# Matmuls that nobody reads ahead of and in the first turns of an attention, and a second norm scaled by ScalarE

## The chip, the cores and the metric

The kernel runs on one core of one Trainium2 chip. The metric is the device time of one execution in microseconds (us), less is better. A core has five engines with a queue each: TensorE (PE), VectorE (DVE), ScalarE (ACT), GpSimd (POOL) and SyncE (SP, which here only issues DMAs). They run side by side and wait for each other with semaphores.

## What is computed

Four sequences of 256 tokens with 256 channels pass through two layers; `ctx` has 128 channels.

```python
x = x + mamba_mixer(ctx, z=layernorm(x))      # selective scan, gated by silu(z)
x = x + ffn(layernorm(x))                     # 8 experts, one per token, and a shared one
x = x + attention(layernorm(x), ctx, pos)     # 32 heads of 8 channels, rotary positions
x = x + low_rank_ffn(layernorm(x))            # 8 experts of rank 64, one per token
```

The change lies where the second line ends and the third begins:

```python
def layernorm(x):
    return (x - mean(x)) / sqrt(var(x) + 1e-5)
def attention(x, ctx, pos):
    q = rope(x @ Wq, pos); k, v = split(ctx @ Wkv); k = rope(k, pos)
    return softmax(q k^T / sqrt(8)) v @ Wout + bout
```

## The kernel before, in words

Everything lies in SBUF as tiles of 128 tokens; `x_tok` is the residual, eight tiles of 256 channels. NB = 4 batches of two tiles each are the unit of most steps. Each engine has one instruction stream, written out by hand in program order, so what stands first in a stream runs first; semaphores (`wait_ge`, `then_inc`) tie the streams. PSUM, `ps`, has eight banks of 512 float32 columns, and the code names the bank of each step.

The experts end with 15 tiles that SP and POOL scatter to memory and that come back as `routed`, four loads of one batch each (L423). Meanwhile PE makes the shared expert's output in four halves (`shared_down`, L702), and DVE adds each to `x_tok` (L1415, `shared_added`). Halves use banks 4 and 5 by turns, so half j waits for the add of half j-2.

Then comes the second norm. For each batch DVE waits for its rows (`gathered[b]`) and adds them (L1433), takes statistics (`batch_stats`, L1167 and L1170, then `ln_stats`); ScalarE makes the reciprocal standard deviation with a logarithm and an exponential (`norm_rstd`, L1028 and L1030, then `ln_rstd`); DVE normalises into `xn`, which lies in `delta` (`normalise`, L1301, then `xn_done`), one batch behind. PE turns the two tiles of a batch (`turn_xn`, L560), ScalarE copies them to `xnT`, which lies in `du` (L1036), PE makes the queries (`queries`, L715) and DVE rotates them (`rotate_queries`, L319 twice, L1424, L328) into `rot`. The first norm, ahead of the experts, uses the same helpers and is not changed.

The attention works on NG = 32 groups of four heads of a batch. POOL builds a group's stack of split queries and keys (`build_group`, L1647 to L1661); it begins once the first batch's queries are rotated, and from the fifth group on it needs all four. In turn i the engines work on several groups at once. PE: the rows of group i (`logit_rows`, L745, in two parts around the next stack) to find each query's maximum; the transposes of stack i+1 (`turn_stack`, L733); the columns of groups i-2 and i-3 (`logit_cols`, L766); the queries again with their shift (`turn_queries`, L756); the values of group i-3 (`values`, L780); `turn_values` of group i-4 (L788). DVE: two row maxima of 128x1024 (L1447), the shift that follows from them (L1458, L1463), and the division by the sums. ScalarE: two exponentials (L1103) and the copies of what PE turned (L1092, L1097, L1109). In the first turns, -1 to 3, only some of these parts exist, since the groups behind haven't begun. `run_turns` writes the first turns out, loops over the middle and writes out the last ones.

A float32 matmul shows as two records in the trace. The order of the second part of a turn's rows in turn 0 is tied to DVE: it waits until all four batches are rotated.

```python
if isinstance(i, int) and i == 0 and g == 2:
    pe.wait_ge(q_rotated, NB)
```

Of the kernel before, what the change touches and what calls it, by code (L numbers as in the profile page):

```python
# [14 lines left out]
ALU = mybir.AluOpType  # L15
ACT = mybir.ActivationFunctionType
# [3 lines left out]
NB, L, DM = 4, 256, 256  # L20
# [55 lines left out]
def build(nc, h, out):  # L76
    ctx = ExitStack()
    with ctx:
# [3 lines left out]
        def sem(name):  # L82
            return ctx.enter_context(nc.semaphore(name))
# [8 lines left out]
        x_tok = sb("x_tok", [P, NT, DM])  # L92
# [173 lines left out]
        x2_done = sem("x2_done")  # L266
# [6 lines left out]
        rows_done, max_done, shift_done = sem("rows_done"), sem("max_done"), sem("shift_done")  # L273
# [163 lines left out]
        def _(pe):  # L437
# [258 lines left out]

            for j in range(4):
                if j >= 2:
                    pe.wait_ge(shared_added, j - 1)
                for t in (2 * j, 2 * j + 1):  # L700
                    for ft in range(KT):
                        ins = mm(ps[:, 4 + j % 2, (t % 2) * DM:(t % 2 + 1) * DM], hidT[:, ft, t * P:(t + 1) * P],  # L702
                                 down_w[:, NE, ft, :], start=(ft == 0 and t % 2 == 0), stop=(ft == 1),
                                 skip_group_check=True)
                ins.then_inc(shared_down, 1)
            pe.wait_ge(shared_added, 4)
# [14 lines left out]
            for b in range(NB):  # L721
                if b + 1 < NB:
                    turn_xn(1, b + 1)
                queries(b)
# [26 lines left out]
            def turn_queries(i, k):  # L751

                pe.wait_ge(shift_done, i + 1)
                pe.wait_ge(turnedT_ready, min(i + 3, NG) if isinstance(i, int) else i + 3)
                for n in range(2):
                    ins = nc.tensor.transpose(ps[:, 0, n * P:(n + 1) * P],  # L756
                                              stack[:, k, n].rearrange("p g r -> p (g r)"), ident)
                ins.then_inc(query_turned, 1)
# [32 lines left out]
            def attention_turn(i, k, live):  # L791
# [8 lines left out]
                if live(1):  # L800
                    turn_stack(i + 1, (k + 1) % SLOTS)
                if live(-4):
                    turn_values(i - 4, k)
# [111 lines left out]
        def _(act):  # L915
# [165 lines left out]
            nc.scalar.preload_act_table_set("natural_log_exp_and_others")  # L1081
            for b in range(NB):
                norm_rstd(1, b)
                if b == 1:
                    copy_xnT(1, 0)
            for b in range(1, NB):
                copy_xnT(1, b)
# [73 lines left out]
        def _(dve):  # L1161
            own = Chain(dve, dve_own)
            vec = nc.vector
# [248 lines left out]
            for j in range(4):  # L1412
                dve.wait_ge(shared_down, j + 1)
                pair = x_tok[:, 2 * j:2 * j + 2, :].rearrange("p t d -> p (t d)")
                vec.tensor_tensor(pair, pair, ps[:, 4 + j % 2, :], ALU.add).then_inc(shared_added, 1)  # L1415

# [12 lines left out]

            for b in range(NB):  # L1430
                dve.wait_ge(gathered[b], 16)
                tiles = slice(2 * b, 2 * b + 2)
                vec.tensor_tensor(x_tok[:, tiles, :], x_tok[:, tiles, :], routed[:, tiles, :], ALU.add) \  # L1433
                   .then_inc(x2_done, 1)
                dve.wait_ge(x2_done, b + 1)
                batch_stats(b)
                if b >= 1:
                    normalise(1, b - 1)
            dve.wait_ge(k_rotated, NB)
            normalise(1, NB - 1)  # L1440
            rotate_queries(0)
            for b in range(1, NB):
                rotate_queries(b)
# [16 lines left out]
            def write_shift_lo(i, k):  # L1460
# [3 lines left out]
                                         op0=ALU.mult, op1=ALU.subtract).then_inc(shift_done, 1)  # L1464
# [277 lines left out]
```

## Time and profile before

| what | us |
|---|---|
| median of 3 unprofiled runs | 412.09 |
| lowest and highest of them | 411.49, 417.1 |
| the profiled execution, its own time | 416.41 |
| its span, from the first to the last instruction | 414.6 |
| PE busy | 368.2 (89%) |
| DVE busy | 288.1 (70%) |
| ACT busy | 245.6 (59%) |
| POOL busy | 202.8 (49%) |
| mean granted clock of PE, of full speed | 0.942 |

Rows, durations and starts come from the profiled execution, with its span as zero; the span is shorter than the time by what lies around it. Busy time says how long an engine had something in work, not whether the end waited for it; for that there is the chain that ended last, and for each instruction the idle time of its engine ahead of it with what ended that. The granted clock is given as a share of 2.4 GHz.

### The profile page before, as it was taken

Reading aid. Unit: us, or ns where it says so; the run is one execution under the profiler, and the core shown is the slowest. Engines: PE = TensorE matmul, PEld = TensorE weight load, DVE = VectorE, ACT = ScalarE, POOL = GpSimd, SP = SyncE. Lnnn points to the kernel's source line nnn. Section 1 sums busy time; section 2 is a strip of 40 time slices with the busy share of each in tenths; the row PEclk is TensorE's granted clock in tenths of the full one; section 3 lists DMA queues with packets and bytes.
Section 4 is the critical chain, followed back from the end, with each engine's and each line's share of the span. In section 5 each row is a group of like instructions: output and inputs, shape, how many; then the busy total and the mean of one; then the engine's idle time right before and its main releaser. Section 6 shows DMA issues by size and latency. Waiting matters only on the chain.

```text
span 414.6 us, 7122 instructions
## 1 busy us (share of the span) xinstructions
PE 368.2 (89%) x2252; PEld 215.6 (52%) x2252; DVE 288.1 (70%) x509; ACT 245.6 (59%) x455; POOL 202.8 (49%) x335
## 2 busy tenths in 40 slices
PE   6766879979989987999994989999999999789997
PEld 2134435545535333566663755655565555464577
DVE  4799999978998372343338886778887777235545
ACT  3769987997883421222221237888888888634111
POOL 0016879967891057787650475755555552300000
PEclk9877989989999989999998866999999999999999
DMA  7235757875410033321115000000000000000002
GB/s 199 82 108 185 231 183 252 254 233 177 119 59 0 0 113 104 63 65 51 51 45 197 0 0 2 2 2 2 0 0 0 0 0 2 0 2 0 2 26 77
DMA packets 21547, 29.93 MB, mean 72 GB/s; under 512 B 4202, under 2 KB 12050, under 8 KB 21522
## 3 DMA queue, kind: packets, MB, share of 16 engines
q1 hardware_dynamic: 20082, 25.68, 19.8%
q0 software_dynamic: 1440, 3.93, 3.4%
q8 instruction: 14, 0.23, 0.2%
q14 instruction: 11, 0.09, 0.1%
HBM read 25.41 MB, written 4.19 MB: 71 GB/s over the span
## 4 chain that ended last, share of the span: by engine, by line
PE 62%; DVE 11%; POOL 11%; issue 9%; ACT 6%; DMA 1%; POOLq 0%; SPq 0%; ACTq 0%; DVEq 0%
PE ps L780 8%; PE ps L659 6%; POOL rot L1577 5%; PE ps L745 5%; POOL read L1577 5%; PE ps L733 4%; PE ps L766 4%; PE ps L756 3%; PE ps L613 3%; PE ps L868 3%; PE ps L892 3%; PE ps L677 3%; DVE stats L1167 2%; PE ps L576 2%; PE ps L702 2%
## 5 line engine op out<-in xcount | busy, mean ns | idle before, releaser
L1447 DVE TENSOR_REDUCE row_max<-ps 128x4 f32<-128x1024 f32 x64 | 78.0, 1221 | 22.6 <-PE ps L745 22.6
L1255 DVE TENSOR_TENSOR_SCAN state<-decay,ps 128x1024 f32<-128x1024 f32 x21 | 47.5, 2275 | 5.0 <-PE ps L498 4.4
L745 PE MATMUL ps<-turnedT 24*128 24x256 f32 x256 | 41.3, 366 | 1.6 <-DVE row_max L1447 0.7
L766 PE MATMUL ps<-queryT,turnedT 26*128 26x256 f32 x256 | 33.3, 336 | 4.4 <-ACT drive L1103 1.3
L983 ACT ACTIVATE gate_z<-rot,b_cols 128x256 f32<-128x256 f32 x84 | 35.6, 496 | 2.5 <-PE ps L498 2.5
L498 PE MATMUL ps<-consts,gate_z 128*128 128x128 f32 x168 | 23.9, 289 | 14.2 <-DVE state L1255 8.0
L1103 ACT ACTIVATE state<-ps 128x1024 f32<-128x1024 f32 x32 | 32.8, 1025 | 4.9 <-PE ps L766 3.7
L1103 ACT ACTIVATE drive<-ps 128x1024 f32<-128x1024 f32 x32 | 32.8, 1025 | 4.5 <-PE ps L766 3.5
L498 PEld LDWEIGHTS ps<-consts,gate_z 128*128 128x128 f32 x168 | 20.3, 149 | 26.1 <-ACT gate_z L983 16.0
L745 PEld LDWEIGHTS ps<-turnedT 24*128 24x128 f32 x256 | 22.3, 193 | 20.7 <-issue 9.8
L510 PE MATMUL ps<-read,consts 128*128 128x512 f32 x64 | 31.2, 611 | 1.2 <-POOL read L1577 1.2
L1577 POOL TENSOR_TENSOR read<-state,c_rows 128x1024 f32<-128x1024 f32 x11 | 26.0, 2363 | 12.1 <-DVE state L1255 12.1
L1665 POOL COPY gu_w<-c_rows 128x64 f32 (+1 forms) x32 | 7.6, 238 | 48.4 <-PE ps L780 48.4
L510 PE MATMUL ps<-rot,consts 128*128 128x512 f32 x64 | 30.5, 610 | 0.7 <-POOL rot L1577 0.7
L966 ACT ACTIVATE decay<-delta,neg_a 128x510 f32<-128x510 f32 x44 | 29.1, 709 | 3.1 <-DVE state L1255 2.6
L1395 DVE TENSOR_TENSOR ctxT<-ps,ctxT 128x256 f32<-128x256 f32 x15 | 6.4, 425 | 29.9 <-ACT ctxT L1069 29.9
L766 PEld LDWEIGHTS ps<-queryT,turnedT 26*128 26x128 f32 x256 | 20.4, 191 | 10.9 <-issue 7.8
L1577 POOL TENSOR_TENSOR rot<-state,c_rows 128x1024 f32<-128x1024 f32 x10 | 23.6, 2360 | 4.6 <-DVE state L1255 4.6
L1092 ACT CAST turnedT<-ps 128x512 fp32r<-128x512 f32 x32 | 18.6, 581 | 8.2 <-PE ps L733 8.2
L1255 DVE TENSOR_TENSOR_SCAN drive<-xdbl,ps 128x1024 f32<-128x1024 f32 x10 | 22.8, 2276 | 1.0 <-ACT xdbl L966 0.5
L733 PE MATMUL ps<-consts,gu_w 128*128 128x128 f32 x128 | 22.7, 304 | 0.0
L1609 POOL DMA_INDIRECT routed_rows<-du,to_row x15 | 14.8, 989 | 12.3 <-DVE du L1401 10.4
(227 smaller groups left out, 833.3 us busy)
## 6 DMA issues: line engine op xcount, KB each, us to landing
c_rows<-bc_saved_rows SPq DMA_DIRECT2D x32, 256.0 KB, 4.0
gu_w<-in_gu_w SPq DMA_DIRECT2D x9, 512.0 KB, 4.9
drive<-bc_saved_rows SPq DMA_DIRECT2D x11, 256.0 KB, 4.8
down_w<-in_down_w SPq DMA_DIRECT2D x9, 256.0 KB, 5.5
x_tok<-in_x SPq DMA_DIRECT2D x1, 1024.0 KB, 6.2
scaled_rows<-decay SPq DMA_DIRECT2D x4, 256.0 KB, 2.3
read<-routed_rows SPq DMA_DIRECT2D x4, 256.0 KB, 3.9
out<-x_tok SPq DMA_DIRECT2D x8, 128.0 KB, 1.7
```

The costliest lines, as they stand in the source:

```text
L498: ins = nc.tensor.transpose(drive_ps[i % 2][:, et * HALF + t * P:et * HALF + (t + 1) * P], scaled_duT[turn % 2][:, t, et * P:(et + 1) * P] ...
L510: ins = mm(y_ps[:, et, :], ident, by_channel_tile(product_of[i % PRODUCTS])[:, et, :], start=False, stop=last, skip_group_check=True)
L733: ins = nc.tensor.transpose(ps[:, 0, n * P:(n + 1) * P], stack[:, k, n].rearrange("p g r -> p (g r)"), ident)
L745: ins = mm(ps[:, ROW_BANKS[g], j * L:(j + 1) * L], rowsT[rows_of(g, SPLIT), k, j * P:(j + 1) * P], keysT[rows_of(g, SPLIT), k, :], start=T ...
L766: ins = mm(ps[:, 4 + g % 2, j * L:(j + 1) * L], keysT[rows_of(g, SPLIT + 2), k, j * P:(j + 1) * P], queryT[k % 2][rows_of(g, SPLIT + 2), : ...
L780: ins = mm(ps[rows_of(g, ROWS), 1, 0:L], v_ones[:, k % 2, j, g, :], prob[k % 2][:, g, j * L:(j + 1) * L], start=(j == 0), stop=(j == 1), t ...
L966: nc.scalar.activation(by_channel_tile(decay_of[i % DECAYS])[:, et, :].rearrange("p (b l) -> p b l", b=2)[:, :, 1:], delta[:, et, c * HALF ...
L983: ins = nc.scalar.activation(scaled_duT[turn % 2][:, t, :], duT[:, 4 * c + t, :], ACT.Identity, scale=b_cols[:, 4 * c + t, n:n + 1])
L1103: nc.scalar.activation(prob[k % 2][:, 2 * pair:2 * pair + 2, :], ps[:, 4:6, :], ACT.Exp, scale=HD ** -0.5).then_inc(exp_done, 1)
L1255: vec.tensor_tensor_scan(into, decay_of[i % DECAYS], drive_ps[i % 2], 0.0, ALU.mult, ALU.add) \
L1447: vec.tensor_reduce(row_max[:, k % 2, :, 2 * pair:2 * pair + 2].rearrange("p j g -> p g j"), ps[:, ROW_BANKS[2 * pair]:ROW_BANKS[2 * pair] ...
L1577: pl.tensor_tensor(by_channel_tile(product_of[i % PRODUCTS]), by_channel_tile(state_of[i % STATES]), for_both(c_row_of[i % C_ROWS]), ALU.m ...
```

## The change

There are four parts.

1. `keep_busy(n, bank)` issues n matmuls of 128x512, identity by `kv_w`, into a bank whose contents nobody reads afterwards. Four stand behind the shared expert, three behind the first transposes of the norm, one each behind the queries of batches 0 and 1 (all bank 3), and in the attention 1, 2, 2 and 1 in the turns -1, 0, 1 and 2 (bank 1), between the next stack's transposes and the second part of the rows.
2. The order of transposes and queries on PE differs a little: `queries(2)` now stands ahead of `turn_xn(1, 3)`.
3. In the second norm DVE no longer normalises. It writes the product of minus mean and rstd into `shift` (`write_shift`), and ScalarE computes `rstd * x + shift` (`normalise`). ScalarE's copies of the turned tiles stand one behind each batch's scaling. The third norm is as before.
4. On DVE the first routed add and its statistics stand ahead of the fourth shared add; the shift of a batch is written behind the next batch's routed add (for batch 0 ahead of it).

The old semaphore `shift_done` of the attention is now called `shift_lo`.

```diff
+            def keep_busy(n, bank):
+
+                for _ in range(n):
+                    mm(ps[:, bank, :], ident, kv_w[:], start=True, stop=True)
+
...
+            keep_busy(4, 3)
             pe.wait_ge(shared_added, 4)
...
             turn_xn(1, 0)
-            for b in range(NB):
-                if b + 1 < NB:
-                    turn_xn(1, b + 1)
-                queries(b)
+            keep_busy(3, 3)
+            turn_xn(1, 1)
+            queries(0)
+            keep_busy(1, 3)
+            turn_xn(1, 2)
+            queries(1)
+            keep_busy(1, 3)
+            queries(2)
+            turn_xn(1, 3)
+            queries(3)
...
                 if live(1):
                     turn_stack(i + 1, (k + 1) % SLOTS)
+                if isinstance(i, int) and -1 <= i < 3:
+                    keep_busy((1, 2, 2, 1)[i + 1], 1)
...
+            def normalise(r, b):
+                act.wait_ge(shift_done, b + 1)
+                for t in (2 * b, 2 * b + 1):
+                    ins = nc.scalar.activation(xn[:, t, :], x_tok[:, t, :], ACT.Identity, bias=shift[:, t:t + 1],
+                                               scale=rstd[:, t:t + 1])
+                ins.then_inc(xn_done, 1)
+
+            norm_rstd(1, 0)
             for b in range(NB):
-                norm_rstd(1, b)
-                if b == 1:
-                    copy_xnT(1, 0)
-            for b in range(1, NB):
+                normalise(1, b)
+                if b + 1 < NB:
+                    norm_rstd(1, b + 1)
                 copy_xnT(1, b)
...
+            for j in range(NB - 1):
+                add_shared(j)
             for b in range(NB):
-                dve.wait_ge(gathered[b], 16)
...
+                add_routed(b)
+                if b >= 2:
+                    write_shift(b - 1)
                 batch_stats(b)
-                if b >= 1:
-                    normalise(1, b - 1)
+                if b == 0:
+                    add_shared(NB - 1)
+                    write_shift(0)
+            write_shift(NB - 1)
             dve.wait_ge(k_rotated, NB)
-            normalise(1, NB - 1)
-            rotate_queries(0)
-            for b in range(1, NB):
+            for b in range(NB):
                 rotate_queries(b)
```

PE's order from the shared expert's output (`ps<-down_w,drive`) to the queries (`ps<-q_w,du`), before; `ps<-consts,delta` are the transposes of the norm:

```order
L702 MATMUL ps<-down_w,drive 128x256 x16
L560 MATMUL ps<-consts,delta 128x128 x8
L715 MATMUL ps<-q_w,du 128x256 x4
L560 MATMUL ps<-consts,delta 128x128 x4
L715 MATMUL ps<-q_w,du 128x256 x4
L560 MATMUL ps<-consts,delta 128x128 x4
L715 MATMUL ps<-q_w,du 128x256 x8
L733 MATMUL ps<-consts,gu_w 128x128 x4
```

And now, where `ps<-kv_w,consts` is the filler, the shared expert's output is L707, the queries L721 and the first stack L745:

```order
L707 MATMUL ps<-down_w,drive 128x256 x16
L700 MATMUL ps<-kv_w,consts 128x512 x4
L560 MATMUL ps<-consts,delta 128x128 x4
L700 MATMUL ps<-kv_w,consts 128x512 x3
L560 MATMUL ps<-consts,delta 128x128 x4
L721 MATMUL ps<-q_w,du 128x256 x4
L700 MATMUL ps<-kv_w,consts 128x512
L560 MATMUL ps<-consts,delta 128x128 x4
L721 MATMUL ps<-q_w,du 128x256 x4
L700 MATMUL ps<-kv_w,consts 128x512
L721 MATMUL ps<-q_w,du 128x256 x4
L560 MATMUL ps<-consts,delta 128x128 x4
```

Seven matmuls stand ahead of the second batch's transposes, and two more among the queries.

PE's order in the first turns, before; L733 turns a stack, L745 makes rows, L756 turns the queries:

```order
L733 MATMUL ps<-consts,gu_w 128x128 x4
L745 MATMUL ps<-turnedT 128x256 x4
L733 MATMUL ps<-consts,gu_w 128x128 x4
L745 MATMUL ps<-turnedT 128x256 x8
L733 MATMUL ps<-consts,gu_w 128x128 x4
L745 MATMUL ps<-turnedT 128x256 x4
L756 MATMUL ps<-consts,gu_w 128x128 x2
```

And now, with L745 for the stack, L757 for the rows and L768 for the queries:

```order
L745 MATMUL ps<-consts,gu_w 128x128 x4
L700 MATMUL ps<-kv_w,consts 128x512
L757 MATMUL ps<-turnedT 128x256 x4
L745 MATMUL ps<-consts,gu_w 128x128 x4
L700 MATMUL ps<-kv_w,consts 128x512 x2
L757 MATMUL ps<-turnedT 128x256 x8
L745 MATMUL ps<-consts,gu_w 128x128 x4
L700 MATMUL ps<-kv_w,consts 128x512 x2
L757 MATMUL ps<-turnedT 128x256 x4
L768 MATMUL ps<-consts,gu_w 128x128 x2
```

Each filler stands ahead of the rows that DVE's next maximum reads.

DVE's order in the second norm, before; L1415 adds a shared half, L1433 a routed pair, L1301 normalises:

```order
L1415 TENSOR_TENSOR x_tok<-x_tok,ps 128x512 x4
L1433 TENSOR_TENSOR x_tok<-x_tok,read 128x512
L1167 BN_STATS stats<-x_tok 128x6 x2
L1170 BN_AGGR mean_var<-stats 128x2 x2
L1433 TENSOR_TENSOR x_tok<-x_tok,read 128x512
L1167 BN_STATS stats<-x_tok 128x6 x2
L1170 BN_AGGR mean_var<-stats 128x2 x2
L1301 TENSOR_SCALAR delta<-x_tok,mean_var,rstd 128x256 x2
```

And now, with L1438 for the shared half, L1444 for the routed pair and L1449 for the shift:

```order
L1438 TENSOR_TENSOR x_tok<-x_tok,ps 128x512 x3
L1444 TENSOR_TENSOR x_tok<-x_tok,read 128x512
L1189 BN_STATS stats<-x_tok 128x6 x2
L1192 BN_AGGR mean_var<-stats 128x2 x2
L1438 TENSOR_TENSOR x_tok<-x_tok,ps 128x512
L1449 SCALAR_TENSOR_TENSOR shift<-mean_var,rstd 128x2
L1444 TENSOR_TENSOR x_tok<-x_tok,read 128x512
L1189 BN_STATS stats<-x_tok 128x6 x2
L1192 BN_AGGR mean_var<-stats 128x2 x2
```

The first routed pair moved ahead of one of the four shared halves, and the normalising instructions are gone from DVE.

## Rows read from the trace of the kernel before

**Rows 1.** The page: the chain by engine (section 4), and the maxima (section 5).

```profile
PE 62%; DVE 11%; POOL 11%; issue 9%; ACT 6%; DMA 1%; POOLq 0%; SPq 0%; ACTq 0%; DVEq 0%
...
L1447 DVE TENSOR_REDUCE row_max<-ps 128x4 f32<-128x1024 f32 x64 | 78.0, 1221 | 22.6 <-PE ps L745 22.6
```

**Rows 2.** Busy time by stretches: PE, PEld, DVE, ACT, POOL, clock, DMA share, GB/s.

```profile
224.00:226.00 2.00, 0.98 (x4) 0.61 (x4) 1.93 (x6) 0.75 (x3) 0.00 (x0) 0.69 0.18 63
...
232.00:233.00 1.00, 1.00 (x6) 0.87 (x6) 0.96 (x3) 0.59 (x1) 0.00 (x0) 1.00 0.00 0
...
240.00:242.00 2.00, 1.23 (x10) 0.92 (x11) 2.00 (x2) 0.43 (x1) 1.84 (x8) 0.96 0.00 0
242.00:244.00 2.00, 1.72 (x9) 1.10 (x8) 1.97 (x5) 0.59 (x1) 0.44 (x2) 0.50 0.00 0
...
300.00:350.00 50.00, 48.35 (x560) 29.34 (x549) 40.18 (x85) 43.69 (x71) 25.30 (x92) 1.00 0.00 0
```

**Rows 3.** The timeline, 219 to 225 us: start, us, engine, line; idle time in brackets.

```profile
219.87 0.69 DVE L1415 TENSOR_TENSOR x_tok<-x_tok,ps 128x512 f32<-128x512 f32 x1 [1.04 <-PE ps L702]
...
222.26 0.30 ACT L1028 ACTIVATE ln_var<-mean_var,eps_col 128x2 f32<-128x2 f32 x1 [9.30 <-DVE mean_var L1170]
...
223.79 0.70 DVE L1301 TENSOR_SCALAR delta<-x_tok,mean_var,rstd 128x256 f32<-128x256 f32 x2
...
224.64 0.98 PE L560 MATMUL ps<-consts,delta 128*128 128x128 f32 x4 [4.81 <-DVE delta L1301]
```

**Rows 4.** Prices: loads of L423; two forms on ScalarE; 128x512 matmuls, half and full clock.

```profile
L423 SPq DMA_DIRECT2D read<-routed_rows x4: 359/466/470, 216.2 to 217.7; - x4
...
DMA to landing us min/median/max: 2.7/3.9/5.1
...
L983 ACT ACTIVATE gate_z<-rot,b_cols 128x256 f32<-128x256 f32 x84 | 35.6, 496 | 2.5 <-PE ps L498 2.5
...
L1021 ACT ACTIVATE gate_z<-x_tok,shift,rstd 128x256 f32<-128x256 f32 x8 | 4.0, 588 | 0.0
...
23.30 3.68 PE L475 MATMUL ps<-u,diag_d 128*128 128x512 f32 x4
...
390.45 1.72 PE ps L868 x4
```

**Rows 5.** The chain that ended last, in order of time: start, us, what.

```profile
231.99 1.74 PE ps L715 x8
...
239.30 0.69 DVE rot L328
...
243.73 0.69 PE ps L756 x2
...
248.87 1.04 PE ps L733 x4
...
251.49 1.89 PE ps L780 x16
...
256.43 1.02 PE ps L780 x16
257.89 0.59 PE ps L733 x4
...
261.48 0.59 PE ps L733 x4
```

**Rows 6.** The timeline, the start of queries' rotations, of the turns, and stack 5.

```profile
231.41 0.43 DVE L319 TENSOR_TENSOR u<-ps,sin_neg 128x256 f32<-128x256 f32 x1 [1.54 <-PE ps L715]
...
237.45 0.60 PE L733 MATMUL ps<-consts,gu_w 128*128 128x128 f32 x4
...
241.27 0.50 PE L745 MATMUL ps<-turnedT 24*128 24x256 f32 x4 [0.73 <-DVE row_max L1447]
...
241.70 1.02 PE L733 MATMUL ps<-consts,gu_w 128*128 128x128 f32 x4
...
254.04 1.11 PE L733 MATMUL ps<-consts,gu_w 128*128 128x128 f32 x4
```

More of the change, by code:

```diff
@@ L265, in build @@
         gathered = [sem(f"gathered{b}") for b in range(NB)]
-        x2_done = sem("x2_done")
+        shift_done = sem("shift_done")
         att_w_loaded, last_w_loaded = sem("att_w_loaded"), sem("last_w_loaded")
@@ L272, in build @@
         stack_turned, turnedT_ready = sem("stack_turned"), sem("turnedT_ready")
-        rows_done, max_done, shift_done = sem("rows_done"), sem("max_done"), sem("shift_done")
+        rows_done, max_done, shift_lo = sem("rows_done"), sem("max_done"), sem("shift_lo")
         query_turned, queryT_ready = sem("query_turned"), sem("queryT_ready")
@@ L751, in turn_queries @@
             def turn_queries(i, k):
-                pe.wait_ge(shift_done, i + 1)
+                pe.wait_ge(shift_lo, i + 1)
                 pe.wait_ge(turnedT_ready, min(i + 3, NG) if isinstance(i, int) else i + 3)
@@ L1411, in _, with add_shared @@
             copy_yo(NS - 1)
-            for j in range(4):
+            def add_shared(j):
                 dve.wait_ge(shared_down, j + 1)
@@ L1415, in _, with add_routed, write_shift @@
                 vec.tensor_tensor(pair, pair, ps[:, 4 + j % 2, :], ALU.add).then_inc(shared_added, 1)
+            def add_routed(b):
+                dve.wait_ge(shared_added, b + 1)
+                dve.wait_ge(gathered[b], 16)
+                tiles = slice(2 * b, 2 * b + 2)
+                own.then_wait(vec.tensor_tensor(x_tok[:, tiles, :], x_tok[:, tiles, :], routed[:, tiles, :], ALU.add))
+            def write_shift(b):
+                dve.wait_ge(ln_rstd, NB + b + 1)
+                vec.scalar_tensor_tensor(out=shift[:, 2 * b:2 * b + 2], in0=mean_var[:, 2 * b:2 * b + 2, 0],
+                                         scalar=-1.0, in1=rstd[:, 2 * b:2 * b + 2], op0=ALU.mult, op1=ALU.mult) \
+                   .then_inc(shift_done, 1)
             q_ps = banks(4, 4).rearrange("p (t d) -> p t d", d=DM)
@@ L1428, in rotate_queries @@
                 add_rotated(vec, q_cos, swapped, 0, b).then_inc(q_rotated, 1)
+            for j in range(NB - 1):
+                add_shared(j)
             for b in range(NB):
-                dve.wait_ge(gathered[b], 16)
[L1432 to L1435, printed above, removed]
+                add_routed(b)
+                if b >= 2:
+                    write_shift(b - 1)
                 batch_stats(b)
-                if b >= 1:
-                    normalise(1, b - 1)
+                if b == 0:
+                    add_shared(NB - 1)
+                    write_shift(0)
+            write_shift(NB - 1)
             dve.wait_ge(k_rotated, NB)
-            normalise(1, NB - 1)
-            rotate_queries(0)
-            for b in range(1, NB):
+            for b in range(NB):
                 rotate_queries(b)
@@ L1463, in write_shift_lo @@
                 vec.scalar_tensor_tensor(out=lo.bitcast(F32R), in0=row_max[:, k % 2], scalar=-1.0, in1=hi,
-                                         op0=ALU.mult, op1=ALU.subtract).then_inc(shift_done, 1)
+                                         op0=ALU.mult, op1=ALU.subtract).then_inc(shift_lo, 1)
             heads = ps[:, 1, L:2 * L].rearrange("p (j g r) -> p j g r", j=2, g=G)
```

## The prediction

> **What bounds the kernel now.** I read the page first: the chain that ended last is 62% TensorE (PE) [rows 1], so a change worth much would have to shorten PE's path. The clock by stretches comes next [rows 2]. The reader is to see four things there. PE sat idle for 4.81 us until 224.64 [rows 3], and the clock averages 0.69 over 224 to 226; it is back at 1.00 at 232. It falls a second time at about 241.9 (0.96 over 240 to 242, 0.50 after that) and is full from 300 to 350; the warm value matmuls of [rows 5] put its return before 256.4. In the stretch before that second fall, 240 to 242, PE was busy for 1.23 of 2 us, so it was no long pause that came ahead of it. TensorE has two levels, 1.2 and 2.4 GHz, and 0.50 is the lower.
>
> What the lower level costs shows in one group at both levels: sixteen records of the value matmuls take 1.89 us at 251.5 and 1.02 us at 256.4; four transposes take 1.11 us at 254.0 and 0.59 us at 257.9 [rows 5, 6]. In the second cold stretch PE is busy nearly without a break (1.72 of the first 2 us [rows 2], and then one piece of PE behind another in the chain [rows 5]), so that stretch is on the path. In the first one it isn't: there PE makes the queries, DVE turns each of the four batches at about 2.15 us (from 231.41 to 239.99 for four, the last instruction being 0.69 us from 239.30), and PE has to wait for the last one [rows 5, 6].
>
> **The second norm.** Before, DVE adds the last shared half at 219.87, adds the first routed pair, takes its statistics, ScalarE starts on rstd at 222.26 (0.30 us for the logarithm, and the exponential behind it), and DVE normalises only at 223.79, behind the second pair's add and statistics; PE's first transposes start at 224.64 [rows 3]. After, DVE's first routed add stands ahead of the last shared add. It can start when the third shared add is over (218.8) and its rows have landed: the quickest of the four loads takes 2.7 us from an issue at 216.2, so 218.9 [rows 4]. Everything of that pair is then 1.5 us earlier: statistics by 220.7, rstd by 221.3. The displaced last shared add (0.69 us) runs beside ScalarE's logarithm and exponential; then DVE writes the shift (some 0.2 us, less than the 0.30 us of ScalarE's logarithm of that size [rows 3]) and ScalarE scales two tiles. This form on ScalarE (128x256, scale and bias per row) isn't in the trace with Identity and a bias from SBUF; the nearest rows are 496 ns (Identity, scale only) and 588 ns (same operands, Silu) [rows 4]. I take 0.55 us, two of them 1.1: normalised at about 222.7, 1.7 us earlier than before. Bounds: 0.4 us less or 0.5 us more; neither matters, since PE is then occupied until 223.2 by filler, below. What DVE gives up, four times 0.70 us, it can't use: it will wait for PE's queries.
>
> **The fillers.** A filler is a 128x512 matmul in float32. Two of that size take 1.72 us at full clock, so 0.86 us each; at half clock two take 3.68 us, so 1.84 [rows 4]. The order of PE has nine in front of the attention (4, 3, 1, 1) and six in its first turns (1, 2, 2, 1): fifteen, 12.9 us of PE time at full clock. The question for each is whether PE was waiting there.
>
> Ahead of the attention I walk PE at full clock. The four: 219.8 to 223.25; before, PE stood idle to 224.64, so these are free. Transposes of batch 0 (0.6) to 223.9. The three: to 226.4. ScalarE has meanwhile copied batch 0 (0.59), scaled batch 1 and is ready at 226.0, so only 0.4 us of these isn't cover. Then transposes 0.6, queries 1.74 (their eight records at full clock [rows 5]), so the first queries are ready at 228.8 instead of 231.4. Filler .86, transposes .6, queries 1.74, filler .86, queries 1.74, transposes .6, copy of batch 3 by ScalarE with its handoffs .85, queries 1.74: sum 9.0, end at 237.7. Before, the queries ended at about the same time (the transposes of stack 0, next on PE, began at 237.45 [rows 6]), at a mixture of both levels. DVE's last rotation starts with them, 237.75, and ends at 239.9, as before at 239.99. **This part is worth nothing by itself**; the fillers eat what the norm and the clock give back.
>
> In the first turns. Before: the transposes of stack 0 at 237.45, rows of turn 0 in two parts, the first part of turn 1's rows at 241.27, stack 2 at 241.70 [rows 6]; shift 0 is turned at 243.73 [rows 5]. After: stack 0 to 238.3, filler to 239.15, rows to 239.65, stack 1 to 240.25, two fillers to 241.95, second part of the rows to 242.45, later than turn 1's rows before. This is where the fillers are on the path: DVE's maxima take 1.22 us each [rows 1] and now stand behind them. Second maximum of turn 0 242.6 to 243.8, first of turn 1 to 245.0, shift written 245.35. On PE: rows of turn 1 to 242.9, stack 2 to 243.5, two fillers to 245.2, rows to 245.7, queries turned to 246.1: 1.7 us later than the 244.42 at which before's were done. From here full clock pays: rows to 246.5, stack 3 to 247.1, filler to 247.95, rows and columns to 248.45, then DVE's maximum and shift hold the queries of turn 1 until 249.1, turn 3 goes to 252.95, and stack 5 is turned from 253.5. Before it began at 254.04 and took 1.11 us rather than 0.59, and the turn_values behind it was cold too. From stack 6 on, turns take 3.59 us (257.89 to 261.48) [rows 5] in both. So I book 0.5 us at stack 5 and 0.3 us for its cold rest: **0.8 us off**. In other words: stack 2 comes 1.2 us late (242.9 against 241.70), and from stack 2 to stack 5 it takes 10.6 us instead of 12.34, 1.7 less with three fillers in it.
>
> Two sides of that. I have the five fillers of turns 0 to 2 (4.3 us) cost 2.5 us: 1.2 ahead of stack 2, and 1.3 of the 2.6 behind it, where DVE holds PE for the other half. If they cost all 4.3, the sum is 1.0 us slower than before; if they cost nothing, 3.3 us faster.
>
> The sum: 414.6 - 0.8 = 413.8 us of span. The profiled execution took 416.41 us, 1.8 more than its span, so it would take 415.6. The median of the unprofiled runs is 412.09; the same 0.8 off gives **411.3**. That the profiled one is 4.3 us above the median can mean that other executions have less cold time than this trace, and then less is to be won: a reason for the upper side.
>
> **A rule against a row.** The second fall at 241.9 came with PE's longest wait in the 3 us before it at 0.73 us [rows 6]. The Trainium skill (TensorE: Matmul & The Clock Gate, section HAM oscillation) lays the fall to pauses between bursts of matmuls. By that rule the second stretch would not have been cold and the six fillers in the turns would be pure cost, some 2.5 us slower; the row disagrees, and I go by the row: the fall can't be tied to pauses alone.
>
> **Rivals.**
> *The clock falls all the same, behind the last filler.* The fall at 241.9 came while PE was working [rows 2], so it can come again, and turns 3 and 4 have no filler. Place: 249 to 256 us. Price: from the transposes of one stack to those of the next it is 3.59 us warm and 5.17 us cold (248.87 to 254.04 [rows 5, 6]), so 1.6 us a turn, two turns 3.2. With -0.8: 2.4 us slower than before, 414.5. It decides from half such a turn on (0.8 us). Against it: from 300 to 350 full turns with the same instructions keep the clock at full [rows 2].
> *The fillers fit into the waits.* DVE's two maxima and the two writes hold each early turn to about 2.9 us whatever PE does, so some filler I put on the path may lie beside them (row of the maxima [rows 1]). Then up to the whole 3.3 us stays, 408.8; I write 408.5, since executions whose second stretch is longer than this trace's would gain more.
> *The second norm's new handoffs become the bound.* Rstd goes from ScalarE to DVE to ScalarE before each scaling, and the copy of the transposes waits behind the scaling in ScalarE's queue. If each batch takes 1 us more than I walk, PE's queries end up to 2 us later and DVE's rotations with them: 413. Against it: ScalarE was idle 9.3 us ahead of its first logarithm here [rows 3].
> *Cold already in the queries.* Fillers at 1.84 us instead of 0.86, four or five of them: +4 to 5 us: 416.
>
> **How the numbers follow.** Forecast 0.42; fillers that fit 0.27; a fall behind them 0.17; handoffs 0.09; cold in the queries 0.05. 2% is 8.2 us, about what a measurement of this kernel can tell from no change. Faster by that much would need 403.8, more than the whole cold time of the attention gives back: 0.03. Slower by it would need 420.4: 0.03. Range 406.5 to 415.5.
>
> **What would show it.** Right: clock 1.00 from 224 to 256; PE's first norm transposes near 223.3; the first queries ready near 228.8 and the last near 237.7; the second part of the first rows near 242; stack 5 near 253.5; turns of 3.6 us after. Wrong: a cold stretch between 240 and 256 in spite of the fillers; DVE waiting for the shift; the last rotation ending much before or after 239.9.

## The result, and the profile after

| | before | changed |
|---|---|---|
| median of 20 runs of each, one chip | 414.94 us | 411.83 us |
| lowest and highest of them | 410.83, 418.98 | 408.41, 414.98 |
| ratio, with its 95% interval | | 0.994 (0.9913 to 0.9967) |
| a second time, 12 runs beside 23 of before | 414.71 us | 411.93 us, 0.9932 (0.9901 to 0.9963) |
| profiled execution: span | 414.6 us | 409.4 us |
| mean granted clock of the profiled execution | 0.942 | 0.979 |

The changed kernel is faster by about 2.5 to 3 us, 0.6 to 0.7%. With more runs, the kernel before has a median of 414.9 rather than the 412.09 of three runs. Each execution also reports its clock: the mean is 0.948 over 35 runs of before and 0.974 over 12 of the changed kernel. The ratios leave out executions that took over 1.5% more than the fastest of their kernel.

From the page of the changed kernel: its span, the busy time, the clock row and the chain by engine.

```profile
span 409.4 us, 7192 instructions
...
PE 366.9 (90%) x2282; PEld 213.6 (52%) x2282; DVE 286.3 (70%) x505; ACT 248.9 (61%) x463; POOL 202.3 (49%) x335
...
PEclk9986999989999998999999999999999999999999
...
PE 63%; POOL 11%; issue 9%; DVE 9%; ACT 6%; DMA 1%; SPq 0%; POOLq 0%; ACTq 0%; DVEq 0%
```

The clock row has a 9 in every slice from the seventeenth on, so through all of the attention. By stretches, the changed kernel in the places of [rows 2] (the columns are those of [rows 2]):

```profile
224.00:226.00 2.00, 2.00 (x12) 1.76 (x11) 0.92 (x5) 1.28 (x3) 0.00 (x0) 1.00 0.00 0
...
242.00:244.00 2.00, 1.88 (x15) 1.32 (x16) 1.87 (x4) 0.38 (x2) 1.02 (x4) 1.00 0.00 0
...
254.00:256.00 2.00, 1.87 (x20) 1.33 (x16) 1.92 (x6) 1.75 (x4) 1.92 (x4) 1.00 0.00 0
300.00:350.00 50.00, 47.95 (x556) 29.10 (x552) 40.13 (x85) 43.25 (x70) 23.48 (x86) 1.00 0.00 0
```

Full clock throughout, and PE busy all the time from 224 to 226, where it had been waiting. (This execution is 2.03 us ahead of the other here, as worked out below; its PE is busy all the time from 220 to 224 too.) The last of those rows answers to the steady turns of [rows 2] and is nearly the same. The timeline of the changed kernel, from the end of the shared expert's output to the first turns:

```profile
217.63 3.60 PE L700 MATMUL ps<-kv_w,consts 128*128 128x512 f32 x8
...
218.77 0.65 DVE L1438 TENSOR_TENSOR x_tok<-x_tok,ps 128x512 f32<-128x512 f32 x1
218.89 0.30 ACT L1042 ACTIVATE ln_var<-mean_var,eps_col 128x2 f32<-128x2 f32 x1 [7.96 <-DVE mean_var L1192]
...
219.65 1.09 ACT L1100 ACTIVATE delta<-x_tok,shift,rstd 128x256 f32<-128x256 f32 x2 [0.23 <-DVE shift L1449]
...
221.07 0.60 PE L560 MATMUL ps<-consts,delta 128*128 128x128 f32 x4
...
221.50 2.74 PE L700 MATMUL ps<-kv_w,consts 128*128 128x512 f32 x6
...
226.82 0.43 DVE L319 TENSOR_TENSOR u<-ps,sin_neg 128x256 f32<-128x256 f32 x1
...
234.96 0.60 PE L745 MATMUL ps<-consts,gu_w 128*128 128x128 f32 x4
...
235.40 1.02 PE L700 MATMUL ps<-kv_w,consts 128*128 128x512 f32 x2
...
239.09 0.51 PE L757 MATMUL ps<-turnedT 24*128 24x256 f32 x8
...
239.63 2.36 DVE L1483 TENSOR_REDUCE row_max<-ps 128x4 f32<-128x1024 f32 x2 [1.20 <-PE ps L757]
...
240.03 1.88 PE L700 MATMUL ps<-kv_w,consts 128*128 128x512 f32 x4
...
250.39 0.66 PE L745 MATMUL ps<-consts,gu_w 128*128 128x128 f32 x4
...
253.98 0.66 PE L745 MATMUL ps<-consts,gu_w 128*128 128x128 f32 x4
```

The displaced shared add is at 218.77; ScalarE's logarithm starts 0.12 us behind it and its two scalings take 1.09 us, as 0.55 each had been booked. To compare it with [rows 3], times must be counted from one point, since this execution reached it 2.03 us earlier (210.73 us against 212.76, in code that the change doesn't touch). I take the first output matmul of the shared expert as zero:

| us from there | before | changed |
|---|---|---|
| first transposes of the norm | 11.88 | 10.34 |
| first rotation on DVE | 18.65 | 16.09 |
| end of the last rotation | 27.23 | 26.57 |
| transposes of stack 0 | 24.69 | 24.23 |
| of stack 2 | 28.94 | 28.80 |
| of stack 5 | 41.28 | 39.66 |
| of stack 7 | 48.65 | 46.84 |
| from stack 7 to the end | 153.19 | 151.83 |

So the 5.2 us between the two spans are 2.0 of chance ahead of the change, 1.8 in its region, and 1.4 behind it. Before has one trace, with a mean clock of 0.942 against 0.948 over its runs, so these are the differences of two executions and not of two averages. The last term lies in the last turns of the attention. Before had a third cold stretch there; L780 are value matmuls, which take 1.09 us at full clock in the turns around it:

```profile
361.01 1.74 PE L780 MATMUL ps<-drive,gu_w 128*32 128x256 f32 x16
```

```profile
360.00:362.00 2.00, 1.42 (x16) 0.94 (x20) 0.19 (x1) 1.32 (x2) 2.00 (x1) 0.83 0.00 0
362.00:363.00 1.00, 1.00 (x10) 0.32 (x3) 0.00 (x0) 0.33 (x2) 0.00 (x0) 0.50 0.00 0
363.00:364.00 1.00, 1.00 (x6) 1.00 (x5) 0.00 (x0) 0.35 (x2) 0.00 (x0) 0.50 0.00 0
```

The columns are those of [rows 2]; the clock is 0.83, 0.50, 0.50. In the changed kernel the same place is warm:

```profile
358.00:362.00 4.00, 3.15 (x38) 1.85 (x30) 0.43 (x2) 2.83 (x5) 0.31 (x1) 1.00 0.02 4
362.00:366.00 4.00, 4.00 (x22) 3.14 (x18) 1.71 (x6) 0.37 (x1) 0.00 (x0) 1.00 0.00 0
```

### The profile page after: what moved, and what is told of

The parts are those of the page before. It is cut to its first block, busy times and chain, and to the rows that moved or that the text cites. A ratio compares the mean times of both kernels' runs of the same rounds, so it can differ in the third digit from the quotient of the medians.

```text
span 409.4 us, 7192 instructions
## 1 busy us (share of the span) xinstructions
PE 366.9 (90%) x2282; PEld 213.6 (52%) x2282; DVE 286.3 (70%) x505; ACT 248.9 (61%) x463; POOL 202.3 (49%) x335
## 4 chain that ended last, share of the span: by engine, by line
PE 63%; POOL 11%; issue 9%; DVE 9%; ACT 6%; DMA 1%; SPq 0%; POOLq 0%; ACTq 0%; DVEq 0%
PE ps L792 8%; PE ps L659 7%; POOL rot L1613 6%; PE ps L757 5%; POOL read L1613 5%; PE ps L745 4%; PE ps L778 4%; PE ps L700 3%; PE ps L768 3%; PE ps L882 3%; PE ps L906 3%; PE ps L677 3%; PE ps L613 3%; PE ps L721 2%; PE ps L576 2%
## 5 line engine op out<-in xcount | busy, mean ns | idle before, releaser
L757 PE MATMUL ps<-turnedT 24*128 24x256 f32 x256 | 39.6, 352 | 0.0
L778 PE MATMUL ps<-queryT,turnedT 26*128 26x256 f32 x256 | 32.1, 326 | 5.3 <-ACT drive L1125 2.1
L510 PE MATMUL ps<-read,consts 128*128 128x512 f32 x64 | 32.3, 628 | 1.2 <-POOL read L1613 1.2
L757 PEld LDWEIGHTS ps<-turnedT 24*128 24x128 f32 x256 | 20.9, 182 | 19.7 <-issue 10.0
L778 PEld LDWEIGHTS ps<-queryT,turnedT 26*128 26x128 f32 x256 | 19.5, 183 | 11.9 <-issue 8.4
L1083 ACT ACTIVATE ctxT<-ps 128x256 f32<-128x256 f32 x15 | 5.7, 383 | 26.7 <-PE ps L659 26.7
L745 PE MATMUL ps<-consts,gu_w 128*128 128x128 f32 x128 | 20.9, 286 | 0.1
```

The costliest lines, as they stand in the source:

```text
L510: ins = mm(y_ps[:, et, :], ident, by_channel_tile(product_of[i % PRODUCTS])[:, et, :], start=False, stop=last, skip_group_check=True)
L745: ins = nc.tensor.transpose(ps[:, 0, n * P:(n + 1) * P], stack[:, k, n].rearrange("p g r -> p (g r)"), ident)
L757: ins = mm(ps[:, ROW_BANKS[g], j * L:(j + 1) * L], rowsT[rows_of(g, SPLIT), k, j * P:(j + 1) * P], keysT[rows_of(g, SPLIT), k, :], start=T ...
L778: ins = mm(ps[:, 4 + g % 2, j * L:(j + 1) * L], keysT[rows_of(g, SPLIT + 2), k, j * P:(j + 1) * P], queryT[k % 2][rows_of(g, SPLIT + 2), : ...
```

## The experiments

Executions of one kernel differ by several us, and their times fall as their mean clock rises (correlation -0.89 over 35 runs of before). So three things stand beside each other for each run: the ratio of times, the distance from the first shared matmul to stack 7, and the distance on to the end, which is good to 0.1 us. Each row's distances come from its one trace.

| kernel | runs | ratio to before, 95% | mean clock | to stack 7 | to the end |
|---|---|---|---|---|---|
| before | 20 to 35 | 1 | 0.948 | 48.65 | 153.19 |
| changed | 20 | 0.994 (0.9913 to 0.9967) | 0.976 | 46.84 | 151.83 |
| changed again | 12 | 0.9932 (0.9901 to 0.9963) | 0.974 | 46.89 | 151.85 |
| no fillers in the turns | 12 | 0.997 (0.9933 to 1.0008) | 0.957 | 48.00 | 153.20 |
| no fillers in front | 12 | 0.9959 (0.9922 to 0.9997) | 0.964 | 48.22 | 151.95 |
| norm alone | 12 | 0.9971 (0.9936 to 1.0006) | 0.953 | 46.56 | 151.61 |
| norm alone again | 12 | 0.9992 (0.9952 to 1.0033) | 0.952 | 48.08 | 153.19 |
| fillers alone | 12 | 0.9995 (0.9953 to 1.0038) | 0.970 | 49.82 | 151.89 |
| adds interleaved, DVE normalises | 12 | 0.9964 (0.9931 to 0.9997) | 0.953 | 48.05 | 153.24 |
| fillers of one row | 4 | 1.0292 (1.0228 to 1.0357) | 0.934 | 60.03 | 151.85 |
| six in front, six in the turns | 6 | 0.9883 (0.9826 to 0.994) | 0.972 | 46.13 | 151.85 |
| the same again | 12 | 0.9952 (0.9914 to 0.999) | 0.966 | 45.75 | 151.95 |
| six in front, turns 1, 1, 2, 1, 1 | 6 | 0.9888 (0.9825 to 0.9951) | 0.977 | 44.53 | 151.68 |
| six in front, turns 0, 1, 1, 1 | 6 | 0.9876 (0.9812 to 0.994) | 0.972 | 43.62 | 151.72 |

### The turns' fillers taken out

```diff
                 if live(1):
                     turn_stack(i + 1, (k + 1) % SLOTS)
-                if isinstance(i, int) and -1 <= i < 3:
-                    keep_busy((1, 2, 2, 1)[i + 1], 1)
```

> The changed kernel without the six fillers in the attention's turns; the nine ahead of it stay. If the clock in the turns is what pays (theory A): full clock to about 240 us, then a cold stretch of 10 to 14 us in the first turns as before the change; stack 0 as in the changed kernel, stack 5 some 1.5 to 2 us later than there; time 0 to 0.5 us under the kernel before. If the second norm alone pays and the fillers do nothing (theory B): 2.5 us under it, as the changed kernel. If the turn fillers cost more than the clock gives back (theory C): under the changed kernel, 3 us or more under before.

The clock is full to about 239.6 us and cold for some 14 us behind that. Stack 0 comes at 24.24, as in the changed kernel, and stack 5 at 40.63, 1.0 us later, where theory A had 1.5 to 2. The ratio, 0.997, is 1.2 us under before, between theory A's 0 to 0.5 and theory B's 2.5, and its interval holds both; theory C's 3 us lies outside. Both late cold stretches are back, the one in the last turns too (153.20). Up to stack 2 this kernel is the changed one without fillers in the turns, at full clock: it turns stack 2 at 28.29, 0.5 us earlier than the changed kernel, and stack 3 at 31.66, 0.9 us earlier though it is cold by then. So much at least did the turns' fillers cost on the way.

### The front fillers taken out

```diff
-            keep_busy(4, 3)
...
-            keep_busy(3, 3)
...
-            keep_busy(1, 3)
...
-            keep_busy(1, 3)
```

> The changed kernel without the nine fillers ahead of the attention; the six in the turns stay. Theory A: a cold stretch somewhere in 224 to 232 as before, but PE's first norm transposes at 222.8 instead of 224.64 (counted as in the trace of before), DVE's first rotation 1 to 2.5 us earlier than before, its last one the same 1 to 2.5 us earlier, and warm turns: 2.5 to 4 us under before. Theory B: 2.5 us under it. If the front fillers are needed for the turns' clock (theory D): a cold stretch in the turns too, and 0 to 1 us under before.

A cold stretch of some 7 us lies in the queries, as before. The first transposes are at 9.96, yet the last rotation ends at 26.69, no earlier than in the changed kernel (26.57): PE's queries at half clock take what the fillers took. Theory A had the last rotation 1 to 2.5 us earlier than before's 27.23; it came 0.5 earlier. A cold stretch of some 3.5 us then stood in turns 3 and 4 in spite of the turns' fillers. All theories' times are inside the interval; theory A's 2.5 to 4 us is at its edge.

### No fillers: the norm alone

Both edits above together.

> The changed kernel with no fillers at all: the new second norm and the new order of adds. Theory A: both cold stretches as before; DVE's first rotation 1.2 to 2.5 us earlier, the attention starts as much earlier and runs as cold as before; 1 to 2 us under before, and 0.5 to 1.5 us above the changed kernel. Theory B: equal to the changed kernel, 2.5 us under. If the fillers alone pay (theory E): equal to before.

> The norm alone once more, no fillers. So far it stands at 0.997 of before and the changed kernel at 0.993 to 0.994, intervals that overlap. Theory B (fillers worth nothing net): 0.994. Theory A (norm about 1.3 us, fillers about 1.2 us on top of it): 0.997 again, mean clock 0.953, and a distance to stack 7 that depends on where the cold stretches fall in this execution: 46.6 to 48.1, the first such trace having been one of the short ones.

The first trace said theory B: it reached stack 7 at 46.56, earlier than the changed kernel. The second, of the same kernel, says 48.08. The clock makes the difference. The first trace of the norm alone, by stretches:

```profile
226.00:230.00 4.00, 4.00 (x22) 3.51 (x22) 3.09 (x8) 1.81 (x5) 0.75 (x3) 1.00 0.00 0
238.00:240.00 2.00, 1.08 (x9) 0.69 (x9) 1.97 (x5) 0.59 (x1) 0.01 (x1) 0.92 0.00 0
240.00:242.00 2.00, 2.00 (x10) 1.35 (x10) 1.62 (x2) 0.37 (x1) 1.18 (x5) 0.50 0.04 8
242.00:246.00 4.00, 3.96 (x26) 2.33 (x24) 3.18 (x6) 2.85 (x4) 3.59 (x10) 0.50 0.00 0
246.00:250.00 4.00, 4.00 (x35) 2.14 (x34) 1.54 (x4) 2.29 (x5) 0.38 (x2) 0.51 0.00 0
250.00:254.00 4.00, 3.86 (x49) 2.43 (x44) 3.09 (x7) 3.31 (x6) 3.27 (x9) 1.00 0.01 2
```

And the second one, which had reached the shared matmuls 1.6 us earlier:

```profile
226.00:230.00 4.00, 4.00 (x19) 3.54 (x18) 3.07 (x7) 1.57 (x3) 1.25 (x5) 0.86 0.00 0
238.00:240.00 2.00, 1.96 (x10) 1.26 (x9) 1.89 (x5) 0.59 (x1) 0.00 (x0) 0.50 0.00 0
240.00:242.00 2.00, 2.00 (x10) 1.21 (x8) 1.79 (x2) 0.37 (x1) 1.40 (x6) 0.50 0.00 0
242.00:246.00 4.00, 3.96 (x27) 2.55 (x28) 3.15 (x7) 3.05 (x5) 3.37 (x10) 0.50 0.01 4
246.00:250.00 4.00, 4.00 (x35) 1.99 (x36) 1.35 (x2) 2.09 (x4) 0.60 (x2) 0.50 0.00 0
250.00:254.00 4.00, 3.93 (x44) 2.74 (x45) 3.25 (x7) 3.48 (x6) 3.16 (x9) 0.87 0.01 2
```

In the first, 226 to 230 is at full clock and the cold stretch of the turns lasts some 10 us; in the second the queries are partly cold, the turns' stretch lasts some 14 us, and the one in the last turns is there as well. One trace of a kernel that goes cold isn't enough to compare it. Over 24 runs the norm alone lies 1.1 us under before (0.9971 and 0.9992); the changed kernel, over 32 runs, 2.9 us (mean of the runs against the mean of before's beside them). About 1.9 us (0.7 to 3.1 at 95%) is thus the fillers'.

### The fillers alone

The kernel before, with the fifteen fillers and PE's order of queries from the change, and nothing of the norm.

> The kernel before with all fifteen fillers and PE's new order of queries, but the old norm (normalised on DVE, adds not interleaved). Theory A: PE waits about 1.4 us between the first four fillers and the first norm transposes, everything behind is about 1.4 us later than in the changed kernel, clock full throughout: about 1 us under before. Theory B: equal to before or 1 us above it. Theory E: 2.5 us under, as the changed kernel.

Worth nothing that could be measured: 0.9995 (0.9953 to 1.0038). The clock is good (0.970), so this isn't for want of clock. Four fillers end at about 221.5 us, and then PE waits for DVE:

```profile
222.97 0.63 PE L560 MATMUL ps<-consts,delta 128*128 128x128 f32 x4 [1.38 <-DVE delta L1315]
...
223.44 2.74 PE L700 MATMUL ps<-kv_w,consts 128*128 128x512 f32 x6
```

Everything is 1.5 us behind the changed kernel from here (first transposes 11.88 against 10.34), and the fillers that follow find PE already late: stack 2 stands at 30.38, 1.4 us behind before's 28.94, and a cold stretch of some 3.5 us still falls in turns 3 and 4. It reaches stack 7 1.2 us later than before and takes 1.3 us less from there to the end. So the two parts of the change are worth more together than one by one. The reading that fits the traces: the fillers take PE time in the queries that only the earlier norm provides. My theory A had 1 us for this kernel.

### One row instead of 128

```diff
-                    mm(ps[:, bank, :], ident, kv_w[:], start=True, stop=True)
+                    mm(ps[:, bank, :], ident[0:1, :], kv_w[0:1, :], start=True, stop=True)
```

> The changed kernel with fillers that use one row of the identity and of the weights instead of 128: as long and at the same places, so all queues are the same, with next to no work in the array. If the fillers act by the clock (theory A): the clock falls as it did before, the fillers take up to 1.7 us instead of 0.86, and the distance to stack 7 is 3 us or more above the changed kernel's 46.84. If they act in another way, or if one row is enough for the clock: full clock or the same distance as the changed kernel.

The sharpest result: 12 us slower than before, with stack 5 at 51.01 where the changed kernel has 39.66. The order of every queue is as in the changed kernel, and PE is as busy. At full clock the first four fillers show 3.70 us, where 128 rows show 3.60 (217.63 in the trace of the changed kernel):

```profile
220.12 3.70 PE L700 MATMUL ps<-kv_w,consts 1*128 1x512 f32 x8
```

In the turns some of the thin fillers ran side by side with rows of the attention (a filler from 254.54, rows from 254.55), so PE's work isn't quite the same there. The difference that all stretches share is the clock:

```profile
226.00:228.00 2.00, 2.00 (x4) 0.66 (x2) 1.07 (x5) 0.40 (x3) 0.00 (x0) 0.50 0.00 0
...
242.00:246.00 4.00, 4.00 (x26) 2.52 (x25) 3.18 (x5) 1.17 (x2) 1.43 (x6) 0.97 0.02 4
...
250.00:252.00 2.00, 2.00 (x3) 0.33 (x1) 0.00 (x0) 0.00 (x0) 0.00 (x0) 0.50 0.00 0
...
254.00:258.00 4.00, 4.00 (x17) 1.96 (x15) 2.21 (x4) 1.50 (x2) 2.45 (x6) 0.50 0.00 0
258.00:262.00 4.00, 4.00 (x30) 2.52 (x32) 2.79 (x5) 2.98 (x6) 1.42 (x6) 0.50 0.00 0
262.00:266.00 4.00, 4.00 (x38) 2.43 (x30) 1.63 (x6) 2.25 (x5) 2.33 (x6) 0.50 0.01 2
```

And its fillers as a group (line, engine, operation, shape, count, then busy time and mean ns of one record):

```profile
L700 PE MATMUL ps<-kv_w,consts 1*128 1x512 f32 x30 | 20.0, 796 | 0.0
```

PE is busy for all of these stretches. The clock fell at about 245.8 with PE busy for the whole 4 us around it (0.97 over 242 to 246) and stayed at 0.50 for some 24 us; the fillers averaged 796 ns a record, 1.6 us each, some of them at full clock and some at half. So what the changed kernel's fillers do, they do by the clock, and a PE that is busy isn't yet a PE that keeps it.

### The norm with DVE's scaling

No fillers; adds interleaved as in the change; DVE normalises each batch behind the next one's routed add (batch 0 ahead of it), ScalarE only makes rstd. PE's new order of queries stays.

```diff
             norm_rstd(1, 0)
             for b in range(NB):
-                normalise(1, b)
                 if b + 1 < NB:
                     norm_rstd(1, b + 1)
...
                 add_routed(b)
                 if b >= 2:
-                    write_shift(b - 1)
+                    normalise(1, b - 1)
                 batch_stats(b)
                 if b == 0:
                     add_shared(NB - 1)
-                    write_shift(0)
-            write_shift(NB - 1)
+                    normalise(1, 0)
+            normalise(1, NB - 1)
```

> No fillers; the adds interleaved as in the changed kernel, but DVE normalises as before the change (no shift, no scaling on ScalarE). If the gain of the norm part comes from the early routed add: first norm transposes at 9.2 to 9.6 us from the first shared matmul (before 11.88, norm alone 9.90), distance to stack 7 within 0.5 us of the norm alone (46.56). If it comes from ScalarE's scaling, which takes 2.8 us off DVE: first transposes early too, but batches 1 to 3 late, DVE's rotations begin 1 us later or more, and the distance is 47.5 to 48.6.

The first transposes come at 9.49 and the last rotation ends at 26.73; the norm alone had 9.90 and 10.18, and 25.38 and 26.76 in its two traces. With the cold stretches in the same places (153.24 and 153.19 to the end) the two kernels reach stack 7 at 48.05 and 48.08. Who scales makes no difference here that these runs could show, so what the norm part gives comes with the early routed add. PE's new order of queries is in both kernels and was not taken out by itself.

### Fewer fillers in front, and moved ones in the turns

```diff
             turn_xn(1, 0)
-            keep_busy(3, 3)
+            keep_busy(2, 3)
             turn_xn(1, 1)
             queries(0)
-            keep_busy(1, 3)
             turn_xn(1, 2)
             queries(1)
-            keep_busy(1, 3)
             queries(2)
```

> The changed kernel with six fillers ahead of the attention (four in the idle time behind the shared output, two behind the first transposes, none among the queries) and the six in the turns as they are. If the fillers among the queries hold up the last rotation (theory B's cost): last rotation 1 to 1.7 us earlier than in the changed kernel (26.6 from the first shared matmul), and if the clock holds in the turns, distance to stack 7 of 45.2 to 45.8 and 1 us under the changed kernel. If those fillers are needed for the clock (theory D): a cold stretch in the turns and 47.5 to 48.5, as without any front filler (48.22).

> Six fillers ahead of the attention and none among the queries, as f1_front_42, which had 6 undisturbed executions from 406 to 417 us. If its gain is real (the fillers among the queries hold up the last rotation): 0.988 to 0.991 of before, last rotation near 24.4, distance to stack 7 44.7 (turns warm) to 46.2 (a short cold stretch in turns 3 and 4). If it was chance: 0.993 to 0.995.

The last rotation ended at 24.40 and 24.33, 2.2 us before the changed kernel's, more than expected. So the three fillers taken out, one behind the first transposes and two among the queries, did hold up the attention. The clock held through the queries and the first turns without them; a cold stretch of some 3.5 us came in turns 3 and 4 in both traces. Stack 7 is reached 0.7 to 1.1 us earlier than in the changed kernel; the times (0.9883, then 0.9952) don't settle whether it is faster.

```diff
-                if isinstance(i, int) and -1 <= i < 3:
-                    keep_busy((1, 2, 2, 1)[i + 1], 1)
+                if isinstance(i, int) and -1 <= i < 4:
+                    keep_busy((1, 1, 2, 1, 1)[i + 1], 1)
```

> As f1, with the turns' fillers moved: one instead of two in turn 0, where DVE waited 1.20 us behind them, and one more in turn 3, where PE waited for ScalarE and the clock fell in the trace of f1. If the moved filler was on the path and the clock holds: distance to stack 7 0.8 us under a warm f1, so 43.9 to 44.5, 0.986 of before. If the added one costs what the other gives: 44.7. If the clock still falls in turns 3 and 4: 45.5 or more.

The clock held, and stack 7 is turned at 44.53, at the upper edge of what was expected. The last version keeps three in the turns:

```diff
-                    keep_busy((1, 2, 2, 1)[i + 1], 1)
+                    keep_busy((0, 1, 1, 1)[i + 1], 1)
```

> As f1, with three fillers in the turns (0, 1, 1, 1) instead of six. If half the filler keeps the clock: distance to stack 7 43.5 to 44.2 and 0.986 of before. If not: a cold stretch of 7 us or more in the turns, distance 46 to 47.2, and 0.991 to 0.995.

The shortest distance of all, with a ratio of 0.9876 (0.9812 to 0.994): 43.62 to stack 7, 3.2 us before the changed kernel. Its trace at the point where the changed kernel's DVE had waited 1.20 us, and the clock of its queries and first turns:

```profile
233.94 1.02 PE L700 MATMUL ps<-kv_w,consts 128*128 128x512 f32 x2
234.90 0.98 PE L755 MATMUL ps<-turnedT 24*128 24x256 f32 x8
...
235.44 2.36 DVE L1481 TENSOR_REDUCE row_max<-ps 128x4 f32<-128x1024 f32 x2 [0.22 <-PE ps L755]
...
238.00 2.35 DVE L1481 TENSOR_REDUCE row_max<-ps 128x4 f32<-128x1024 f32 x2
```

```profile
210.00:230.00 20.00, 19.32 (x85) 14.12 (x83) 14.62 (x40) 8.13 (x20) 5.92 (x12) 1.00 0.37 118
230.00:250.00 20.00, 17.91 (x150) 10.86 (x151) 16.49 (x27) 10.39 (x18) 14.21 (x42) 1.00 0.00 1
```

DVE's wait ahead of the two maxima is down to 0.22 us, and both stretches are at 1.00. From the first shared matmul to the end its trace takes 195.3 us; the changed kernel's two take 198.7, before's 201.8. The intervals of its time and of the changed kernel's overlap, so that it is faster than the changed kernel rests on these distances. It stands on six runs and one trace; whether three fillers hold the clock in every execution is open.

## Why the prediction was right, and what in it was too small

**The direction and the range** held, and so did the forecast of a change too small for 2%. The range of 406.5 to 415.5 asked little: before's own median over 20 runs, 414.94, lies in it. The size was off: 0.8 us forecast, 2.5 to 3 measured (3.2 in the traces, from the first shared matmul on). The nearness of 411.3 to the 411.83 measured is worth nothing: before's median moved by 2.9 us between 3 and 20 runs. The 4.3 us between the profiled execution and the median, from which I argued that others would have less cold time, shrank to 1.5 with it.

**The second norm.** Right to within 0.2 us in each term: first transposes at 10.34 (walked 10.5), 1.09 us for two scalings (1.1), first rotation at 16.1 (16.0). The logarithm came 1.3 us earlier than before, not 1.5. That ScalarE's scaling and its handoffs would not be the bound was right too; PE's next thing was filler.

**The front fillers.** "This part is worth nothing by itself" was nearly right: 0.66 us at the end of the last rotation, for norm and fillers together. But the reading behind it, that the fillers eat what norm and clock give back, was the key, and I didn't follow it to its end: without three of them the rotation ends 2.2 us earlier and the clock is still full.

**The turns.** The step that was mis-sized is what the turns' fillers cost, and it was mis-sized by the length of PE's pieces. I added shown durations as if pieces stood end to end. In the trace of the changed kernel four transposes start at 221.07 and take 0.60, and the filler behind them starts at 221.50: such a piece occupies its queue 0.43 us, and 0.17 of the shown time overlaps the next. Over the queries this, with first transposes 0.15 us earlier, made stack 0 come 0.7 us before its time in the walk (24.23 against 24.9). In the turns the rows added to it: I walked the second part of turn 0's rows and the first of turn 1's as 0.5 and 0.45 us, and they ran side by side, eight records in 0.51 us at 239.09. Stack 2, which I had 1.2 us later than before, came 0.1 us earlier (28.80; walked 30.1), and stack 5 at 39.66 (walked 40.7). Beside the kernel without them, the turns' fillers cost 0.5 us at stack 2, where I had booked 1.2 against before. The fillers of turn 1 did fit: DVE's maxima run without a break there (2.36 us for two from 239.63), while PE's fillers run from 240.03 to 241.91. In turn 0 they cost what I said in kind: DVE waits 1.20 us.

**What was left out.** The cold stretch in the last turns of the attention (0.50 at 362 us) was in the trace of before, 1.4 us of the difference, and the sum had no term for it. It is gone in all eight traces with 128-row fillers in the turns; without fillers there it stands in four of five. Those four are the ones whose first turns were cold for some 14 us, the fifth had some 10. But the length of the earlier stretch doesn't decide it: with fillers of one row the first turns were cold for some 24 us, and from stack 7 to the end it took 151.85 us, without the late stretch. What decides it stays open, so that whether the change takes it away in every execution is open too.

**Adding up,** in the two traces: 0.8 forecast, 1.1 for pieces that overlap, 1.4 for the dip in the last turns: 3.3, against 3.2 measured.

**Rivals.** *The fillers fit into the waits* named 3.3 us and the mechanism was half right (turn 1, not turn 0); its 408.8 started from a median of before that was 2.9 us too low. *The clock falls behind the last filler* happens, for some 3.5 us in turns 3 and 4, in the kernels whose schedule was moved (no front fillers, fillers alone, six in front with 1, 2, 2, 1), not in the two traces of the changed kernel. *Handoffs* and *cold in the queries* didn't occur.

**The rule against the row.** The row was the right guide. The clock of before fell at 241.9 behind waits of PE of at most 0.73 us, and with fillers of one row it fell at 245.8 and stayed at 0.50 with PE busy for 4.00 of 4 us. The Trainium skill (TensorE: Matmul & The Clock Gate, HAM oscillation) lays such a fall to idle gaps of PE. No such gap stood ahead of these two falls, so the measurement decides here.

## What to carry to other kernels

Matmuls that nobody reads can buy clock, but each has a price on PE's own path: put them where PE waits, drop them where another engine waits for PE next, and move the work that ends PE's wait first. Nine fillers in better places reached stack 7 3.2 us earlier than the fifteen here, in one trace. Measure such a change on many executions, and beside them on a distance inside the trace that starts behind the code that varies, in more than one trace: two traces of one kernel that goes cold differed by 1.5 us in that distance.

## What the runs showed of the hardware that wasn't expected

- Four float32 matmuls of 512 columns on one row of weights took PE about as long as four of 128 rows (3.70 us shown against 3.60, both at full clock), and did not keep the clock: 0.50 with PE busy for 4.00 of 4 us, where the kernel with 128-row fillers at the same places had 1.00.
- The time from stack 7 to the end falls in two groups with nothing between them, 153.2 us in four traces and 151.6 to 151.95 in ten, by whether a cold stretch comes some 100 us behind stack 7. All four had been cold for some 14 us in the first turns; the trace with 24 us there is in the other group.
- Code that no version changes takes 209.1 to 213.1 us up to the first shared matmul, with cold stretches of the clock at different places in different executions.
